# Layer 0: GpSimd adds the transform, ScalarE normalises x; FFN pass: GpSimd scales x, VectorE takes three tiles of h

**Trace summary.** One profiled execution on the slowest core, in us unless ns is written; L12 is line 12 of the kernel. 1 busy time (PEld: TensorE's weight loads), 2 busy tenths in 40 slices (PEclk: granted clock), 3 DMA queues, 4 the chain that ended last, 5 costly groups with the idle time before them and its releaser, 6 DMA issues. The chain is left out here.

```text
span 650.6 us, 9453 instructions; the slowest of 8 cores (645.7 to 650.6 us)
## 1 busy us (share of the span) xinstructions
PE 510.9 (79%) x3512; PEld 278.6 (43%) x3512; DVE 482.6 (74%) x958; ACT 242.4 (37%) x390; POOL 244.3 (38%) x230
## 2 busy tenths in 40 slices
PE   3989998987899899999465165988568789872895
PEld 3444544635346364646134122434233334442563
DVE  4167668886968969696989858688757989874672
ACT  3215244352343526344422055787420156101111
POOL 3004135170371706254633167476220054422341
PEclk9999999999799999999777568998759899987898
DMA  8612003031020101001000078100000000000000
GB/s 246 215 34 77 2 1 98 1 88 55 1 98 1 65 2 31 35 2 66 0 2 0 0 178 256 42 1 1 2 0 1 0 2 2 0 2 0 0 1 32
DMA packets 16003, 26.65 MB, mean 41 GB/s; under 512 B 3877, under 2 KB 10062, under 8 KB 15830
## 3 DMA queue, kind: packets, MB, share of 16 engines
q1 hardware_dynamic: 15958, 26.05, 13.1%
HBM read 24.98 MB, written 1.33 MB: 40 GB/s over the span
## 5 line engine op out<-in xcount | busy, mean ns | idle before, releaser
L474 POOL TENSOR_SCALAR_AFFINE_SELECT pt<-pt 128x1024 f32<-128x1024 f32 x64 | 71.4, 1138 | 158.8 <-ACT pt L561 158.6
L561 ACT ACTIVATE pt<-psum 128x1024 f32<-128x1024 f32 x64 | 62.1, 1022 | 55.8 <-PE psum L734 55.8
L1003 DVE TENSOR_REDUCE top<-psum 128x8 f32<-128x264 f32 (+3 forms) x64 | 50.2, 826 | 36.6 <-PE psum L705 36.4
L668 PE MATMUL psum<-wckv,xt 128*128 128x512 f32 x128 | 66.7, 658 | 0.8 <-ACT xt L533 0.8
L758 PE MATMUL psum<-pt,v 128*32 128x512 f32 x256 | 35.8, 633 | 20.0 <-POOL pt L474 10.5
L1408 POOL TENSOR_TENSOR h<-up,gate 128x512 f32<-128x512 f32 x32 | 40.8, 1293 | 18.1 <-ACT up L1573 12.2
L668 PEld LDWEIGHTS psum<-wckv,xt 128*128 128x128 f32 x128 | 37.9, 313 | 19.7 <-issue 10.2
L1567 ACT ACTIVATE gate<-psum,sw 128x512 f32<-128x512 f32 (+1 forms) x48 | 33.1, 692 | 18.1 <-PE psum L1530 13.5
L732 PE MATMUL psum<-qt,kpad 32*128 32x512 f32 x256 | 37.8, 660 | 2.1 <-ACT pt L561 2.1
L1883 POOL TENSOR_SCALAR_AFFINE_SELECT d_pt<-d_pt 128x512 f32<-128x512 f32 x16 | 15.7, 1006 | 52.5 <-ACT d_pt L1927 52.5
L1033 DVE STREAM_TRANSPOSE nt<-psum 128x512 f32<-128x512 f32 x32 | 22.6, 706 | 15.2 <-PE psum L758 15.2
(11 more groups left out here) (353 smaller groups left out, 1107.4 us busy)
## 6 DMA issues: line engine op xcount, KB each, us to landing
xin<-in_x SPq DMA_DIRECT2D x8, 512.0 KB, 6.3
ctx_t<-in_ctx_t SPq DMA_DIRECT2D x8, 512.0 KB, 5.8
xres<-in_x_mirrored SPq DMA_DIRECT2D x8, 512.0 KB, 4.9
rot<-in_rot SPq DMA_DIRECT2D x1, 1024.0 KB, 12.6
raw_weight<-in_l0f_down SPq DMA_DIRECT2D x1, 704.0 KB, 8.4
f_raw<-in_l1f_down SPq DMA_DIRECT2D x1, 704.0 KB, 10.1
raw_weight<-in_l0f_gate SPq DMA_DIRECT2D x1, 640.0 KB, 8.0
raw_weight<-in_l0f_up SPq DMA_DIRECT2D x1, 640.0 KB, 4.8
```

The lines of the kernel that those rows point to most:

```text
L474: pool.affine_select(out=p, in_=p, pattern=[[0, 2], [1, S]], compare_op=ALU.is_ge, fill=0.0, base=1, channel_multiplier=-CF).then_inc(mask ...
L561: act.activation(pt[:, n % 2, 2 * i:2 * i + 2, :], quad[:, 2 * i:2 * i + 2, :], ACT.Exp, scale=D ** -0.5)\
L668: last = pe.matmul(KV[:, :], xt[:, k, i:i + CF * (NC - 1) + 1:CF], wckv[:, i, k, :], start=i == 0 and k == 0, stop=i == CF - 1 and k == KT ...
L1003: last = dve.tensor_reduce(top[:, t, :, 2 * f:2 * f + 2], quad[:, :, OFF[t]:OFF[t] + 2 * nk].rearrange("p r (e k) -> p r e k", e=2), AX.X, ...
```

**Old kernel.**

- median of 3 runs: 655.52 us (652.18 to 657.09)
- the profiled execution: 652.33 us, span of its slowest core 650.6 us
- busy in the span: PE 510.9 us (79%), DVE 482.6 (74%), POOL 244.3 (38%), ACT 242.4 (37%)
- layer 0: 0 to about 370 us; one turn about 34.9 us
- 240 to 280 us: PE busy 38.63 us, DVE 33.24, ACT 16.83, POOL 14.85, granted clock 1.00
- 280 to 320 us: PE busy 34.20 us, DVE 33.93, granted clock 0.96
- 340 to 370 us: the end of layer 0: VectorE alone most of the time
- FFN pass: about 373 to 457 us; roundings of x end at 420.2, 429.2 and 438.5 us
- 400 to 420 us: PE busy 13.74 us, DVE 12.22, ACT 10.89, POOL 9.94
- 420 to 440 us: PE busy 17.26 us, DVE 18.02, ACT 17.03, POOL 15.44

**Computes.**

```python
x = x + _L0_attn_ref(_layernorm(x), ...)     # compressed keys, softmax, W_out, then fft over columns and over tokens, real part
x = x + _L0_xattn_ref(_layernorm(x), ctx_1024, ...)
x = x + _L0_ffn_ref(_layernorm(x), ...)

def _act_fake_quant(x, clip_factor):
    scale = jax.nn.sigmoid(clip_factor) * jnp.max(jnp.abs(x)) / QMAX      # one maximum over all 8 batches
    return jnp.clip(_ste_round(x / scale), -QMAX - 1.0, QMAX) * scale

def _L0_ffn_ref(x, clip_x, clip_down, w_gate, w_up, w_down):
    xq = _act_fake_quant(x, clip_x[0])
    gate = jnp.einsum('bsh,ih->bsi', xq, _weight_fake_quant(w_gate))     # 704 hidden columns
    up = jnp.einsum('bsh,ih->bsi', xq, _weight_fake_quant(w_up))
    h = _act_fake_quant(jax.nn.silu(gate) * up, clip_down[0])            # again one maximum over all batches
    return jnp.einsum('bsi,hi->bsh', h, _weight_fake_quant(w_down))
```

**Patch.**

- Layer 0: the eight additions of the transform of batch b - 1 are issued by GpSimd after the last mask of turn b (VectorE keeps those of the last batch). ScalarE then normalises x in place for the seven other batches, and VectorE reduces that to one absolute maximum, in place of a maximum, a minimum and six small steps. Quantising the three weights is cut in three parts each and spread over turns.
- FFN pass: x of the seven others is there normalised. GpSimd scales, clips and rounds all four row tiles in two steps, VectorE only subtracts the rounding constant; VectorE takes tiles 1, 3 and 5 of h and GpSimd 0, 2 and 4. GpSimd normalises the core's own batch in turns 3 and 4.
- Layer 1's weights: those of the small products are loaded first and have semaphores of their own.

```diff
--- before.py
+++ after.py
-POOL_TILES = (0, 1, 3, 4)
+POOL_TILES = (0, 2, 4)
...
-POOL_ROWS = 2
...
+WEIGHT_PARTS = (((0, 0), (0, 1), (0, 2)), ((1, 0),), ((1, 1),), ((1, 2),), (), ((2, 0), (2, 1)), ((2, 2),), ())
...
+        def add_transform(eng, b):
+
+            xr = residual(b)
+            pairs = xr.rearrange("p (u v) d -> p u v d", u=2)
+            a, s = tr[:, 0:2 * NCOS].rearrange("p (v d) -> p v d", v=2), tr[:, 2 * NCOS:].rearrange("p (v d) -> p v d", v=2)
+            eng.wait_ge(bias_added.sem, bias_added.at(b, 2))
+            eng.wait_ge(tr_copied.sem, tr_copied.at(b, 1))
+            for u in range(2):
+                w = pairs[:, u, :, 0:NCOS]
+                eng.tensor_tensor(w, w, a, ALU.add).then_inc(fft_step.sem, 1)
+                w = pairs[:, u, :, NCOS:D]
+                eng.tensor_tensor(w, w, a[:, :, NSIN:0:-1], ALU.add).then_inc(fft_step.sem, 1)
+            for u in range(2):
+                eng.wait_ge(fft_step.sem, fft_step.at(b, 2 * u + 2))
+                w = pairs[:, u, :, 1:NCOS - 1]
+                eng.tensor_tensor(w, w, s, (ALU.subtract, ALU.add)[u]).then_inc(fft_step.sem, 1)
+                w = pairs[:, u, :, NCOS:D]
+                eng.tensor_tensor(w, w, s[:, :, ::-1], (ALU.add, ALU.subtract)[u]).then_inc(fft_step.sem, 1)
...
-                if b == 1:
+                if b == 3:
...
+                if n == 1 and b:
+                    pool.wait_ge(renorm_done.sem, renorm_done.at(b - 1, 1))
...
                 mask(b, 3)
+                if b:
+                    add_transform(pool, b - 1)
...
+            def renormalise(b):
+
+                act.wait_ge(shift2_done.sem, shift2_done.at(b, 1))
+                for t in range(TT):
+                    last = act.activation(residual(b)[:, t, :], residual(b)[:, t, :], ACT.Identity, bias=shift2[:, t:t + 1],
+                                          scale=rstd[:, 1, t:t + 1])
+                last.then_inc(renorm_done.sem, 1)
...
                 cross(b, 1)
+                if b >= 2:
+                    renormalise(b - 2)
...
             copy_transform(B - 1)
+            renormalise(B - 2)
...
-            def add_transform(b):
...
+            def end_transform(b):
...
                 moments(b, 1, bn2, aggr2)
-                dve.tensor_reduce(ext[:, 0, :], residual(b), AX.X, ALU.max)
-                dve.tensor_reduce(ext[:, 1, :], residual(b), AX.X, ALU.min).then_inc(ext_done.sem, 1)
+            def next_shift(b):
+
                 dve.wait_ge(rstd2_done.sem, rstd2_done.at(b, 1))
                 dve.wait_ge(aggr2.sem, aggr2.at(b, TT))
+                if b:
+                    dve.wait_ge(renorm_done.sem, renorm_done.at(b - 1, 1))
+                dve.scalar_tensor_tensor(shift2[:, :], mv[:, 1, :, 0], -1.0, rstd[:, 1, :], ALU.mult, ALU.mult).then_inc(shift2_done.sem, 1)
+
+            def next_peak(b):
+
+                dve.wait_ge(renorm_done.sem, renorm_done.at(b, 1))
+                dve.tensor_reduce(high[:, :], residual(b).rearrange("p t n -> p (t n)"), AX.X, ALU.max, apply_absolute_value=True)\
+                   .then_inc(extreme.sem, 1)
+                dve.wait_ge(extreme.sem, extreme.at(b, 1))
+                dve.tensor_tensor(peak[:, 0:1], peak[:, 0:1], high[:, :], ALU.max).then_inc(kept.sem, 1)
+                dve.wait_ge(kept.sem, kept.at(b, 1))
+
...
+            def quantise_weight(n, part):
...
+                if part == 0:
...
+                elif part == 1:
...
+                else:
...
                     divide(b - 1, 1)
                     turn_o(b - 1, 1)
                     fold(b - 1)
-                else:
-                    quantise_weight(0)
-                if b >= 2:
-                    add_transform(b - 2)
+                for n, part in WEIGHT_PARTS[b]:
+                    quantise_weight(n, part)
                 if more:
                     keys_values(b + 1)
                 if b + 3 < B:
                     moments(b + 3, 0, bn, aggr)
                 turn_n(b, 0)
                 if b >= 2:
+                    end_transform(b - 2)
                     next_moments(b - 2)
                 turn_n(b, 1)
+                if b >= 3:
+                    next_peak(b - 3)
                 divide(b, 0)
                 turn_o(b, 0)
                 if b + 3 < B:
                     shifts(b + 3)
-                if b == 1:
-                    quantise_weight(1)
                 turn_n(b, 2)
                 if b == 0:
                     spread_bias()
                 if more:
                     maxima(b + 1, 0, 0, (0, 1, 2))
                 if b >= 2:
-                    next_peak(b - 2)
+                    next_shift(b - 2)
                 if more:
                     maxima(b + 1, 1, 0, (3,))
                 if b == 0:
@@ -1293,18 +1338,20 @@
                     maxima(b + 1, 2, 1, (0, 1, 2))
                     maxima(b + 1, 3, 1, (3,))
                     minus_maxima(b + 1)
-                if b == 2:
-                    quantise_weight(2)
             turn_n(B - 1, 3)
             divide(B - 1, 1)
             turn_o(B - 1, 1)
             fold(B - 1)
-            add_transform(B - 2)
+            end_transform(B - 2)
             next_moments(B - 2)
+            next_peak(B - 3)
+            next_shift(B - 2)
+            add_transform(dve, B - 1)
+            end_transform(B - 1)
             next_peak(B - 2)
-            add_transform(B - 1)
             next_moments(B - 1)
-            next_peak(B - 1)
+            own_extremes()
+            own_peak()
 
 
 def quantised_ffn(nc, ins, g):
...
             @block.sync
             def _(sp):
-                reorder_own(sp, g, own_written, own_read, lambda: load_own(sp, ins, g))
+                load_mix(sp, ins, g)
+                reorder_own(sp, g, own_written, own_read)
+                load_own(sp, ins, g)
 
             @block.gpsimd
             def _(pool):
-                def scale_x(b, first=False):
-
-
-                    if not first:
-                        pool.wait_ge(rounded.sem, rounded.at(b - 1, 2))
+                def scale_x(b):
+
+                    pool.wait_ge(rounded.sem, rounded.at(b - 1, 1))
                     if b == OWN:
-                        pool.wait_ge(own_rq.sem, 1)
-                    rows, tiles = xs[:, 0:POOL_ROWS, :], at(b * TT, POOL_ROWS)
-                    pool.tensor_tensor(rows, x[:, tiles, :], mean_rstd[:, tiles, 0].unsqueeze(2).broadcast_to([P, POOL_ROWS, D]),
-                                       ALU.subtract).then_inc(scaled.sem, 1)
+                        pool.wait_ge(own_normal.sem, 2)
+                    src = own_n[:, :, :] if b == OWN else x[:, at(b * TT, TT), :]
+                    pool.tensor_scalar(xs[:, :, :], src, level[:, 0, 1:2], QMAX, ALU.mult, ALU.min).then_inc(scaled.sem, 1)
                     pool.wait_ge(scaled.sem, scaled.at(b, 1))
-                    pool.tensor_tensor(rows, rows, rq[:, tiles].unsqueeze(2).broadcast_to([P, POOL_ROWS, D]), ALU.mult)\
-                        .then_inc(scaled.sem, 1)
+                    pool.tensor_scalar(xs[:, :, :], xs[:, :, :], -QMAX - 1, ROUND, ALU.max, ALU.add).then_inc(scaled.sem, 1)
+
+                def normalise_own(i):
+
+                    mr = mean_rstd[:, own_tiles, i].unsqueeze(2).broadcast_to([P, TT, D])
+                    if i:
+                        pool.wait_ge(own_normal.sem, 1)
+                        pool.tensor_tensor(own_n[:, :, :], own_n[:, :, :], mr, ALU.mult).then_inc(own_normal.sem, 1)
+                    else:
+                        pool.wait_ge(own_read.sem, 16 * 2)
+                        pool.tensor_tensor(own_n[:, :, :], x[:, own_tiles, :], mr, ALU.subtract).then_inc(own_normal.sem, 1)
 
                 def multiply(b, n, first=False):
 
...
+                    if OWN - 4 <= b < OWN - 2:
+                        normalise_own(b - OWN + 4)
...
-                scale_x(0, first=True)
                 scale_x(1)
...
                 def round_x(b):
 
-                    if b:
-                        dve.wait_ge(rounded.sem, rounded.at(b - 1, 2))
-                    if b == OWN:
-                        dve.wait_ge(own_rq.sem, 1)
-                    for t in range(POOL_ROWS, TT):
-                        n = b * TT + t
-                        dve.tensor_scalar(xs[:, t, :], x[:, n, :], mean_rstd[:, n, 0:1], rq[:, n:n + 1], ALU.subtract, ALU.mult)\
-                           .then_inc(dve_scaled.sem, 1)
-                    dve.wait_ge(dve_scaled.sem, dve_scaled.at(b + 1, 0))
+                    if b == 0:
+                        dve.tensor_scalar(xs[:, :, :], x[:, 0:TT, :], level[:, 0, 1:2], QMAX, ALU.mult, ALU.min).then_inc(scaled.sem, 1)
+                        dve.wait_ge(scaled.sem, 1)
+                        dve.tensor_scalar(xs[:, :, :], xs[:, :, :], -QMAX - 1, ROUND, ALU.max, ALU.add).then_inc(scaled.sem, 1)
                     dve.wait_ge(scaled.sem, scaled.at(b, 2))
```

(101 more changed lines are left out.)

4 lines of the change are left out of this document (removed).

**Estimate beforehand.** TensorE was taken to bound layer 0, running almost without a break, and neither TensorE nor one engine alone the first FFN pass. Gains of 5 + 7 + 2.5 + 5.5 = 20 us gave 635.5 us, range 626 to 646.

**After the run.** New time over old: 0.9929, so faster.

The changed kernel takes 650.51 us (median of 10 runs, 649.2 to 650.93), the kernel before 655.56 us (median of 10, 652.18 to 657.09). The ratio is 0.9929, with a 95% interval of 0.991 to 0.9947: faster by 0.7%, where 3% had been forecast. The profiled execution of the changed kernel took 649.61 us. In the experiments some executions ran slower, with a lower granted clock on one die; ratios leave them out and so differ a little from the quotients of the medians given.

A forecast was written before the change was run, and what follows sets the result against it.

The forecast's parts named there:

- 5 us in layer 0: Layer 0: with the weights quantised in pieces, 5 us of TensorE's waits come back.
- shorter turns of the FFN pass: FFN pass: a block takes 8.1 us in place of 9.06, 0.9 less, eight times: 7 us.
- an earlier start of it: Start of the FFN pass: the first rounding of x starts about 2.5 us sooner.
- a transfer no longer waited for: First FFN pass: mix weights load first and alone, removing a 6.2 us wait for a transfer; 5.5 us counted.
- two single-source steps: FFN pass, GpSimd: these plus three products take about 6 us a block.
- GpSimd would hold these adds: Layer 0: eight adds take some 5 us on GpSimd and fit the 17.40 us free between masks of successive blocks.
- "Nothing": End of layer 0: no gain, as a new chain (copy, normalise, maximum) eats what VectorE gives up.
- Normalising x in layer 0: Layer 0: ScalarE's four normalisations (2.07 us) fit a gap of 2.43 us ahead of its next step.
- late masks in layer 0: Layer 0 rival: adds of 1.8 us end 3.4 us past mask due, seven blocks slip; near 663 us; no separate chance.

**Why the prediction was wrong.**

It forecast 635.5 us (626 to 646) by four gains: 5 us in layer 0, 7 us from shorter turns of the FFN pass, 2.5 us from an earlier start of it, 5.5 us from a transfer no longer waited for. The measured 650.51 us (655.56 before) lies outside, and the gain of 0.7% is under the 1% to which 0.9 had been given.

**The main cause.** The step that failed is the price of GpSimd's work in the FFN pass: "two single-source steps" of about 1 us each, three products beside them, "about 6 us" a block. The two tensor_scalar steps that scale, clip and round x, over 128x1024 with two operations each take 3.71 and 3.64 us. With three products of 1.3 us GpSimd is busy 11.2 us of a turn, and the turn grew from 9.06 to 12.04 us where 8.1 had been forecast. The FFN pass went from 92.7 to 106.2 us. ScalarE waited 26.7 us and VectorE 25.9 us in the pass for the products that stood behind these steps in GpSimd's queue.

That the two steps are the cause is shown by taking them away with the rest of the change kept. With one tensor_tensor of 1.89 us on GpSimd and clipping and rounding on VectorE, the pass took 82.0 us and the kernel 626.84 us (ratio 0.9565, 0.9536 to 0.9594). With all scaling on VectorE the pass took 87.0 us and the ratio was 0.964 (0.961 to 0.967), which clears the new split of the tiles. The form by itself is a smaller part: with one tensor_scalar of one operation in place of that tensor_tensor the step took 2.84 us and the pass 82.9.

The 1 us had no row of its own under it. The nearest were affine_select over 1024 elements (1.1 us) and tensor_tensor over 512 (1.04 us), and the step was taken to cost as they do. No row had a wide tensor_scalar on GpSimd, and the range should have carried that. VectorE did the second of the two steps in 0.69 us where GpSimd took 3.64. GPSIMD Engine Reference of the Trainium skill, section Engine selection, has one-input steps on GpSimd at roughly line rate; the 3.64 us here do not agree with that for tensor_scalar, and the measurement decides.

**Shorter turns.** Even with a cheap step the gain was over-counted. The gain of 0.9 us a turn came from adding up busy times per engine. With the tensor_tensor step the turn is 8.75 us, and before it was 9.0 us (69.1 us between the first and the last rounding, less the 6.15 us waited for the transfer, by seven): 0.25 us, not 0.9. No engine is full there; ScalarE waits 16.3 us of that pass for TensorE, and GpSimd 22.0 us for ScalarE's copies. What sets the 8.75 us was not isolated.

**Start and transfer.** An earlier start of the pass (2.5 us) and the wait for a transfer that was to go (5.5 us) both held. From the peak of x to the first rounding's start it took 6.39 us before and 4.26 after, 2.1 less. The products with layer 1's weights started with no wait for a transfer, where 6.15 us had been lost.

**Layer 0.** The direction held and the size did not: 5 us were counted and 14.9 came on the slowest cores, 16.7 by the medians of the eight. The 5 us were counted as what cutting the weights' quantisation in pieces would give. Runs of the parts show otherwise. The pieces alone, put into the kernel before, made it slower, 670.13 us (ratio 1.0218), and layer 0 longer by 14.2 us. The adds of the transform on GpSimd alone gave 649.2 us (0.9889), layer 0 shorter by 6.0 us. Both together gave 640.12 us (0.9761), layer 0 shorter by 15.0 us. So the two don't add up: the pieces stand just ahead of the copies of keys and values that TensorE waits for, which costs as long as VectorE has 5 us of adds in the same place, and pays once GpSimd has them. (What VectorE keeps of the adds also moved behind those copies, so the engine and the place in the queue are not told apart.) That GpSimd would hold these adds (0.68 us each) without being late for its mask was forecast and held: TensorE waited 10.5 us for masks before and 8.1 after (40 to 345 us). "Nothing" had been counted at the stage's end, and behind the last copy of the transform that held: from there to the peak it took 12.1 us before and 12.8 after. The turns up to the last gave 9.7 us. The last turn gave 5.9: from ScalarE's copy of the row maxima to that last copy of the transform it took 48.2 us before (311.10 to 359.26) and 42.3 after (301.42 to 343.70). Before, TensorE had lost 8.5 us there to a transpose that stood behind VectorE's adds. The prediction has no term for it.

**Normalising x in layer 0** was counted as free and cost nothing: by the medians of the eight cores layer 0 ends at 353.75 us with it and at 355.75 us without. On the slowest cores alone (356.47 and 356.36) the 2 us do not show. Whether they come from VectorE's single absolute maximum was not tried apart.

**The sum.** Layer 0 gives 14.9 us and the stage after the pass 1.3, together 16.2. The pass takes back 13.5: its turns 15.3 us, the removed wait already taken off, its end 0.4, less 2.1 at its start. That leaves 2.7 us between the two profiled spans (650.6 and 647.9), and 5.05 us between the medians; the profiled execution before, 652.33 us, was 3.2 us under its median. That the kernel got faster at all is luck as far as the prediction goes: with the 5 us that it counted for layer 0 in place of 14.9, it would have been some 5 us slower than before (an estimate, 650.51 + 9.9 = 660.4 us). The rival that the prediction priced, late masks in layer 0, did not come.

**What to carry to other kernels.**

Before work moves to GpSimd, find a row of that very instruction form and width there; two tensor_scalar steps of 3.6 to 3.7 us each in place of the 1 us counted decided this case, and a tensor_tensor with a broadcast operand did the scaling in 1.9 us. A full engine in the middle of a ring delays all others, so look for what stands behind the new work in its queue. Two edits on one in-order queue are to be timed together and apart: here one alone cost 14 us, the other alone gave 6, and both gave 15.

**What was not expected of the hardware.**

- GpSimd's tensor_scalar over 128x1024 f32 took 3.71 us with a per-partition operand and two operations, 3.64 us with two constants, and 2.84 us with a per-partition operand and one operation. Its tensor_tensor of the same width with a broadcast operand took 1.89 us, and with two full operands 2.35 us or more. Why the form is slower was not tried. It is not VectorE beside it: two of the steps with no VectorE instruction beside them took 3.71 and 3.65 us.
- VectorE's steps stretch beside GpSimd. With all scaling on VectorE, its first step (x times the level, clipped above) took 0.75 us at the least and 1.81 at the most. Six of its scaling steps (five first, one second) that ran beside a product of GpSimd ended 0.54 to 0.55 us after that product did; one of them (timelines of VectorE and GpSimd):

```profile
386.57 1.81 DVE L1488 TENSOR_SCALAR xs<-x,level 128x1024 f32<-128x1024 f32 x1
```

```profile
386.57 1.27 POOL L1463 TENSOR_TENSOR h<-up,gate 128x512 f32<-128x512 f32 x1 [3.12 <-ACT up L1622]
```

SBUF — State Buffer of the Trainium skill, section SBUF: two separate sides, has the two engines share one pair of ports, which the one that starts first holds for a whole instruction while the other is blocked (of VectorE's steps, those in a two-port mode or with two inputs in SBUF). The ends 0.54 us behind the product agree with that.

- GpSimd's own second tensor_scalar step spread by 14 ns over seven of them (3634 to 3648 ns). Nothing but VectorE's maxima of h and its products from PSUM ran beside them.
